# Reordering loads, statistics, evictions and bias sums in a conditioned linear-attention block on eight cores

## The diff under test

It gives several instruction lists another order. In the DMA queue Wq and the two broadcast rows come ahead of the turns of z, and each load of x pairs 6 and 7 has its place between turns. TensorE makes the size sum of Wk, and turns z tiles 2 and 3, ahead of the third fp32 chunk; it makes the size sum of Wq after product (2, 1), and the bias product after (3, 0) instead of (2, 3). VectorE takes statistics 3 before the scale of Wk, statistics 6 and 7 and the sizes of Wq ahead of the maxima, and sums the bias columns earlier. ScalarE makes the late pairs 4, 5 and 6 ahead of the evictions of k, evicts the turned q before it splits wo, and leaves the first eight high_s to VectorE. GpSimd adds gate times bias to the residual after wo_lo.

```diff
@@ -203,7 +203,7 @@
             kmax_done m_step m_ready exp_done eh_ready el_ready s_step s_ready_k s_diag_ready rs_ready g_group g_bank
             gT_act gT_dve ctx_done ctx_ready
             q_done q_kept qmax_done qsub_done qexp_done qsum_done qinv_done qnorm_done qT_done qT_ready
-            y_done y_stats y_aggr y_step ystat_ready n_act n_dve n_turned s_ready sh_ready sl_ready
+            y_done y_stats y_aggr y_step ystat_ready n_act n_dve n_turned s_ready sh_ready sh_act sl_ready
             o_done gob_ready xg_ready fin_ready stored""".split()
         S = {n: ctx.enter_context(nc.semaphore(n)) for n in names}
         wk_in = [ctx.enter_context(nc.semaphore(f"wk_in{j}")) for j in range(C)]
@@ -258,13 +258,15 @@
                 sp.dma_start(raw_a[:, j, :], chunked(Wk)[:, j, :]).then_inc(wk_in[j], 16)
             for g in range(NO, NO + RING):
                 load_x(g)
-            for t in range(TG, LATE):
-                turn_z(t)
             sp.dma_start(raw_b[:, :, :], chunked(Wq)).then_inc(S["wq_in"], 16)
-            load_x(6)
-            load_x(7)
             sp.dma_start(gate_row[:, :], as_row(cond).broadcast_to([P, D])).then_inc(S["gate_in"], 16)
             sp.dma_start(gob_row[:, :], as_row(out_b).broadcast_to([P, D])).then_inc(S["outb_in"], 16)
+            turn_z(4)
+            turn_z(5)
+            load_x(6)
+            turn_z(6)
+            turn_z(7)
+            load_x(7)
             for t in range(LATE, 2 * NP):
                 turn_z(t)
 
@@ -379,6 +381,7 @@
 
             pool.wait_ge(S["z_ready"], 2 * NO)
             pool.wait_ge(S["zh_dve"], 2 * NO)
+            pool.wait_ge(S["wo_lo"], 1)
             gate_residual()
             root_y(0, 0, 1)
             root_y(1, 1, 2)
@@ -489,39 +492,33 @@
                 keep_z32(0, i)
             make_z(2)
             make_z(3)
-            keep_z32(1, 0)
-            keep_z32(1, 1)
-            keep_k32_first(0)
-            keep_k32_first(1)
-            keep_z32(1, 2)
-            keep_z32(1, 3)
-            keep_k32_first(2)
-            keep_k32_first(3)
+            for i in range(C):
+                keep_z32(1, i)
             make_z(4)
             make_z(5)
-            high_weight_k(2)
+            for j in range(C):
+                keep_k32_first(j)
             make_z(6)
             make_z(7)
+            high_weight_k(2)
             high_weight_k(3)
             keep_k32_second(0)
             keep_k32_second(1)
             late_pair(4)
+            late_pair(5)
+            late_pair(6)
             for h in range(1, GR):
                 for j in range(C):
-                    if (h, j) == (1, 0):
-                        late_pair(5)
                     keep_k(h, j)
-                    if (h, j) == (1, 0):
+                    if (h, j) == (1, 3):
+                        late_pair(7)
+                    elif (h, j) == (2, 1):
                         high_weight_q(0)
                         high_weight_q(1)
-                    elif (h, j) == (1, 1):
-                        late_pair(6)
-                    elif (h, j) == (1, 2):
+                    elif (h, j) == (2, 2):
                         high_weight_q(2)
                         high_weight_q(3)
-                    elif (h, j) == (1, 3):
-                        late_pair(7)
-                    elif (h, j) == (3, 0):
+                    elif (h, j) == (3, 1):
                         keep_bias(0, qb_row[:, :], 1.0)
                     if h == GR - 1 and j > 0:
                         exp_k(j - 1)
@@ -533,16 +530,18 @@
                 elif n == 8:
                     exp_q(2)
                     exp_q(3)
+            keep_qT(0)
+            keep_qT(1)
 
             act.wait_ge(S["silu_t_ready"], 1)
             act.activation(spent[:, :], silu_t[:, 0:1], ACT.Silu)
             for j in range(C):
                 scale_value_weight(j)
+            keep_qT(2)
+            keep_qT(3)
             keep_bias(1, vb_row[:, :], Z_SCALE)
             act.wait_ge(S["scale_ready"], 3)
             act.activation(wo[:, 0, :, :], raw_b[:, :, :], ACT.Identity, scale=top_r[:, 2:3]).then_inc(S["wo_hi"], 1)
-            for t in range(NT):
-                keep_qT(t)
 
             act.wait_ge(S["g_bank"], 1)
             act.activation(gT[:, 0, :], ps[:, G_BANK, :], ACT.Copy).then_inc(S["gT_act"], 1)
@@ -562,7 +561,7 @@
             def high_s(n):
                 act.wait_ge(S["s_ready"], n + 1)
                 act.activation(s_part_of(sT[:, 0, :, :, :], n), s_part_of(s_sb, n), ACT.Copy,
-                               scale=top_r[:, 3:4]).then_inc(S["sh_ready"], 1)
+                               scale=top_r[:, 3:4]).then_inc(S["sh_act"], 1)
 
             def silu_pair(j):
                 act.wait_ge(S["n_turned"], NT)
@@ -574,11 +573,9 @@
             normalise_y(0)
             for j in range(C):
                 silu_tile(0, j)
-                high_s(j)
             normalise_y(2)
             for j in range(C):
                 silu_tile(1, j)
-                high_s(C + j)
             for j in range(C):
                 silu_pair(j)
                 high_s(2 * C + j)
@@ -761,15 +758,11 @@
             high_z(2)
             high_z(3)
             pair_stats(2)
+            pair_stats(3)
             scale_weight(0, inv_k)
             high_weight_k(0)
-            pair_stats(3)
             high_z(4)
             high_z(5)
-
-            dve.wait_ge(S["k32_ready"], C)
-            dve.tensor_tensor(kb_col[:, :], ps[:, K_BANK:K_BANK + C, PT], cols[:, KB:KB + C], ALU.add).then_inc(
-                S["kb_ready"], 1)
             low_z(4)
             low_z(5)
             high_weight_k(1)
@@ -777,6 +770,10 @@
             high_z(7)
             low_z(6)
             low_z(7)
+
+            dve.wait_ge(S["k32_ready"], C)
+            dve.tensor_tensor(kb_col[:, :], ps[:, K_BANK:K_BANK + C, PT], cols[:, KB:KB + C], ALU.add).then_inc(
+                S["kb_ready"], 1)
             low_weight(wk, raw_a, 0, 0, "wk_hi", 1, "wk_lo")
             low_weight(wk, raw_a, 0, 1, "wk_hi", 2, "wk_lo")
             low_weight(wk, raw_a, 0, 2, "wk_hi_act", 1, "wk_lo")
@@ -789,35 +786,35 @@
             dve.wait_ge(S["silu_t_ready"], 1)
             dve.scalar_tensor_tensor(out=silu2[:, :], in0=silu_t[:, :], scalar=1.0, in1=cols[:, CO:CO + C],
                                      op0=ALU.add, op1=ALU.mult).then_inc(S["silu2_ready"], 1)
-
-            PAIR_AT = {(0, 2): 6, (1, 0): 7}
-            for h in range(GR):
-                for j in range(C):
-                    if (h, j) in PAIR_AT:
-                        pair_stats(PAIR_AT[h, j])
-                    column_max(h, j)
-                    if h == GR - 1:
-                        finish_max(j)
-                        if j > 0:
-                            low_e(j - 1)
-                    if (h, j) == (0, 1):
-                        dve.wait_ge(S["wq_in"], 16)
-                        link(size_part(raw_b, 0, C // 2))
-                    elif (h, j) == (0, 3):
-                        link(size_part(raw_b, C // 2, C))
-                        size_weight(1, True)
-                    elif (h, j) == (1, 0):
-                        scale_weight(1, inv_q)
-                    elif (h, j) == (1, 2):
-                        low_weight(wq, raw_b, 1, 0, "wq_hi", 1, "wq_lo")
-                        low_weight(wq, raw_b, 1, 1, "wq_hi", 2, "wq_lo")
-                    elif (h, j) == (2, 0):
-                        low_weight(wq, raw_b, 1, 2, "wq_hi", 3, "wq_lo")
-                        low_weight(wq, raw_b, 1, 3, "wq_hi", 4, "wq_lo")
-                    elif (h, j) == (2, 1):
-                        dve.wait_ge(S["bias_in"], 16)
-                        sum_columns(t_bias[:, 0, :], [raw_b[:, i, :] for i in range(C)], cols[:, NB:NB + C],
-                                    S["t_bias_ready"], row=bias_in_row[0:1, 1, :])
+            pair_stats(6)
+            column_max(0, 0)
+            column_max(0, 1)
+            pair_stats(7)
+            column_max(0, 2)
+            column_max(0, 3)
+
+            dve.wait_ge(S["wq_in"], 16)
+            link(size_part(raw_b, 0, C))
+            size_weight(1, True)
+            for j in range(C):
+                column_max(1, j)
+            scale_weight(1, inv_q)
+            column_max(2, 0)
+            dve.wait_ge(S["bias_in"], 16)
+            sum_columns(t_bias[:, 0, :], [raw_b[:, i, :] for i in range(C)], cols[:, NB:NB + C], S["t_bias_ready"],
+                        row=bias_in_row[0:1, 1, :])
+            column_max(2, 1)
+            column_max(2, 2)
+            low_weight(wq, raw_b, 1, 0, "wq_hi", 1, "wq_lo")
+            low_weight(wq, raw_b, 1, 1, "wq_hi", 2, "wq_lo")
+            column_max(2, 3)
+            low_weight(wq, raw_b, 1, 2, "wq_hi", 3, "wq_lo")
+            low_weight(wq, raw_b, 1, 3, "wq_hi", 4, "wq_lo")
+            for j in range(C):
+                column_max(GR - 1, j)
+                finish_max(j)
```

(46 more changed lines are left out.)

## The program it belongs to

```python
xn = layer_norm(x, norm_g, norm_b)
q = (xn @ Wq + bq).reshape(B, T, H, dh)
k = (xn @ Wk + bk).reshape(B, T, H, dh)
v = (xn @ Wv + bv).reshape(B, T, H, dh)
q = softmax(q, axis=-1)
k = softmax(k, axis=1)
ctx = einsum('bnhd,bnhl->bhdl', k, v)
y = einsum('bnhd,bhdl->bnhl', q, ctx).reshape(B, T, D)
scale, shift = split(silu(emb) @ emb_W + emb_b, 2, axis=-1)
h = layer_norm(y, sn_g, sn_b) * (1.0 + scale) + shift
h = silu(h) @ out_W + out_b
return x + gate_msa * h
```

## Baseline

| | |
|---|---|
| median of 3 executions | 176.68 us (176.4 to 178.05) |
| profiled execution, its own time | 178.43 us |
| span of its slowest core (core 5) | 176.6 us |
| spans of all cores | 171.2 to 176.6 us |
| TensorE busy | 140.7 us (80%) |
| VectorE busy | 111.1 us (63%) |
| ScalarE busy | 81.2 us (46%) |
| GpSimd busy | 37.6 us (21%) |
| chain of waits, by engine | PE 35%, DVE 23%, ACT 18%, DMA 15%, issue 4%, SPq 3% |

### One profiled run, no edit

One profiled execution on the slowest core, in us unless ns is written; L12 is line 12 of the kernel. 1 busy time (PEld: TensorE's weight loads), 2 busy tenths in 40 slices (PEclk: granted clock), 3 DMA queues, 4 the chain that ended last, 5 costly groups with the idle time before them and its releaser, 6 DMA issues.

```text
span 176.6 us, 2072 instructions; the slowest of 8 cores (171.2 to 176.6 us)
## 1 busy us (share of the span) xinstructions
PE 140.7 (80%) x697; PEld 81.4 (46%) x697; DVE 111.1 (63%) x217; ACT 81.2 (46%) x152; POOL 37.6 (21%) x71
## 2 busy tenths in 40 slices
PE   0079988599319970799999999999939999978983
PEld 0058876488203420244444444454415358763442
DVE  0595459924954499415689998748949052376562
ACT  2163098093059930025898590099064011029940
POOL 4376240380735595000000000000000000043000
PEclk9999999789965996579999999999995799999999
DMA  5897007989962498000562669999970000000013
GB/s 134 248 308 266 0 0 137 126 206 290 196 123 37 98 187 158 0 0 0 103 135 49 132 119 247 282 188 266 140 247 0 0 0 0 0 6 0 21 75 143
DMA packets 38863, 20.61 MB, mean 117 GB/s; under 512 B 34211, under 2 KB 34499, under 8 KB 38852
## 3 DMA queue, kind: packets, MB, share of 16 engines
q1 hardware_dynamic: 38800, 20.45, 53.3%
q10 hardware_dynamic: 52, 0.02, 0.1%
HBM read 11.03 MB, written 1.05 MB: 68 GB/s over the span
## 4 chain that ended last, share of the span: by engine, by line
PE 35%; DVE 23%; ACT 18%; DMA 15%; issue 4%; SPq 3%; POOL 1%; ACTq 0%; DVEq 0%; POOLq 0%
PE ps L1044 12%; PE ps L997 7%; DMA zT<-eT 6%; DMA x_ring<-in_x 6%; PE ps L987 5%; ACT raw_a L564 3%; ACT z_sb L404 3%; DMA x_own<-in_x 3%; DVE eT L646 2%; DVE t_bias L656 2%; SPq L238 2%; PE ps L1143 2%; ACT kT L445 2%; DVE k_max L632 2%; ACT kT L559 2%
## 5 line engine op out<-in xcount | busy, mean ns | idle before, releaser
L1044 PE MATMUL ps<-zT,z 128*128 128x512 f16 x192 | 44.5, 392 | 0.2 <-DMA zT<-eT 0.2
L997 PE MATMUL ps<-zT,wk 128*128 128x256 f16 (+1 forms) x192 | 37.6, 364 | 6.8 <-DMA zT<-z 6.8
L997 PEld LDWEIGHTS ps<-zT,wk 128*128 128x128 f16 x192 | 20.6, 108 | 24.4 <-issue 14.0
L1044 PEld LDWEIGHTS ps<-zT,z 128*128 128x128 f16 x192 | 19.3, 101 | 23.6 <-issue 3.2
L632 DVE TENSOR_REDUCE k_max<-kT 128x1 f32<-128x512 f32 x16 | 10.6, 675 | 15.9 <-ACT kT L445 15.9
L355 POOL TENSOR_SCALAR y_var<-y_mv 128x1 f32<-128x1 f32 (+1 forms) x3 | 0.6, 194 | 88.8 <-DVE y_mv L922 88.8
L445 ACT ACTIVATE kT<-ps,inv_k 128x512 f32<-128x512 f32 x12 | 8.1, 682 | 20.7 <-PE ps L997 20.7
L339 POOL TENSOR_TENSOR z<-z_sb,z 128x512 f16<-128x512 f32 x12 | 13.9, 1168 | 7.7 <-ACT z L408 6.2
L465 ACT ACTIVATE eT<-z_sb 128x512 f16<-128x512 f32 x16 | 10.1, 630 | 10.3 <-DMA zT<-eT 9.9
L646 DVE TENSOR_TENSOR eT<-z_sb,eT 128x512 f16<-128x512 f32 x16 | 10.8, 688 | 4.2 <-ACT eT L465 4.2
L404 ACT ACTIVATE z_sb<-x_ring,nmr,root 128x512 f32<-128x512 f32 x12 | 9.6, 822 | 4.4 <-POOL nmr L330 4.4
(11 more groups left out here) (128 smaller groups left out, 208.7 us busy)
## 6 DMA issues: line engine op xcount, KB each, us to landing
x_ring<-in_x SPq DMA_DIRECT2D x6, 512.0 KB, 10.1
raw_a<-in_Wk SPq DMA_DIRECT2D x4, 256.0 KB, 7.0
raw_b<-in_Wq SPq DMA_DIRECT2D x1, 1024.0 KB, 9.0
wv<-in_Wv SPq DMA_DIRECT2D x1, 1024.0 KB, 8.7
raw_b<-in_out_W SPq DMA_DIRECT2D x1, 1024.0 KB, 10.8
raw_a<-in_emb_W SPq DMA_DIRECT2D x1, 1024.0 KB, 6.5
wk<-in_emb_W SPq DMA_DIRECT2D x1, 1024.0 KB, 5.3
out_own<-z_sb SPq DMA_DIRECT2D x3, 256.0 KB, 2.2
```

Of the source, the lines that this page charges most:

```text
L997: return pe.matmul(ps[:, K_BANK + j, first:end], wk[:, s, i, j * P:(j + 1) * P], zT[:, zT_slot(h), sz, i, first:end], start=begins, stop=ends)
L1044: last = pe.matmul(ps[:, G_BANK + c, :], z16[:, t, z, c * P:(c + 1) * P], e[:, s, t % TG, :], start=(t == 0 and n == 0), stop=(t == 2 * NP ...
```

## Timing with the edit

Run time went down by 8.0%.

The changed kernel takes 162.12 us (median of 4 executions, 161.86 to 163.95), the kernel before 176.88 us (4 executions). The ratio is 0.9201, with a 95% interval of 0.9100 to 0.9301: 14.8 us less. Some runs further down fell on a chip that grants TensorE a lower clock, about 0.84 where the first gave 0.97 (the kernel before took 192.2 us there); they are read by their ratio to the kernel before on the same chip, or beside each other.

What follows compares the result with a forecast made beforehand. Between 30 and 86 us TensorE is on the chain but limited by two waits. The terms 13.8 + 2 + 2.5 + 1.2 - 1 = 18.5 us gave 158.2 us, shaded to 159 us, eight in ten between 154.5 and 165.5.

Steps and rivals of the forecast that it cites:

- Loads: K stage: with Wq issued early and load 6 behind turns 4 and 5, third group of k starts about 7.3 us earlier.
- two still stretches of TensorE: Between 30 and 86 us: TensorE waits 4.1 us for transposed z and 6.5 us for the column sum; 13.8 us gained.
- Bias sum: K stage: column sum moves up on VectorE and is read one product later, so the 6.5 us wait goes whole.
- Clock: After each still stretch the granted clock falls to about half for two slices; shorter gaps give 2 us back.
- The turn of q behind the split of wo: Before TensorE turns q at 132.9 us: keep_qT ahead of ScalarE's wo eviction saves some 2.5 us.
- The late residual: GpSimd's residual, moved late, shares time with VectorE's short chain: 1 us lost.
- The tail: Eight high_s leave ScalarE, 3.2 us, but the last statistics come later on VectorE: 1.2 us gained.

## Looking back

### Why the prediction was right, with wrong sizes that cancelled in part

The forecast was 159 us, with a range of 154.5 to 165.5 us; it came to 162.1 us, ratio 0.920. The direction, the main mechanism and the range held. Most terms of the sum had a wrong size, one by a factor of nearly six, and that the sum came close is in part luck.

The main cause of the faster time is that TensorE waits less in the k stage and works there at a higher clock. From the second half of the fp32 products of k to the first product of q its waits fell from 16.1 to 3.4 us and its work from 46.8 to 40.9 us, and q starts at 67.54 us instead of 85.81 us, 18.3 us earlier.

1. Loads. The forecast saw two still stretches of TensorE, 4.1 and 6.5 us; the trace has two more ahead of them, of 2.7 us each. It said that x pair 6, no longer behind Wq, would let GpSimd split tile 11 near 41 us and the third group of k start near 45 us instead of 52.3 us. GpSimd's wait of 5.5 us for the statistics of that pair (which VectorE makes, not GpSimd, as the forecast had it) is gone, tile 11 was split by 39.9 us, and the group started at 44.1 us. But the wait right ahead of the group only shrank from 4.1 to 3.4 us. The 8.2 us are made of 2.7 us by which the first split products of k start earlier, 2.7 us of waiting for the sizes of Wq that went, 1.7 us by which the products ahead run faster, 0.7 us of the wait itself and 0.4 us for the size sum, which moved behind. With the old order of loads put back in the changed kernel the wait ahead of the group was 7.7 us instead of 3.4 us, the group started 4.5 us later, and the time was 4.4 us longer by the medians, 3.5 us by the ratios. With the new loads alone in the kernel before the group started 5.4 us earlier and the time was 4.4 us shorter (ratio 0.975). So the loads are 4.5 to 5.4 us of the 8.2 us; the rest came with the engines' lists.
2. Bias sum. The forecast was that the wait of 6.5 us goes whole. It did. With the sum put back at its old place TensorE waited 6.3 us for it, and the stretch from the first split product of k to q was 9.2 us longer than in the same kernel with the sum early and the residual early; both ran on a chip where the kernel before took 192.2 us.
3. Clock. The forecast counted 13.8 us of waits and 2 us for the granted clock that no longer falls behind them. The waits gave 12.7 us and the work 5.9 us with nothing removed from it, at a mean granted clock of 0.96 instead of 0.84. The split products of k took 33.5 us of TensorE's time instead of 37.6 us and the bias product 1.0 us instead of 2.1 us. The clock's term was too small by almost 4 us.
4. The turn of q behind the split of wo. The forecast was 2.5 us. From the third size sum to the turn of the embedding sums TensorE took 7.0 us instead of 12.5 us: 5.5 us. The 3.2 us wait is gone, and so are the slower products behind it (24 products in 5.3 us, not 7.4 us, and the turn itself in 1.1 us, not 1.9 us), which the forecast had not counted. No run tried this by itself.
5. The late residual, the step that failed. The forecast said that the residual on GpSimd, moved late, "shares time with VectorE's short chain: 1 us lost". GpSimd's two adds of 2.3 us each met two operations of four elements, which then took 2.2 and 2.3 us instead of 0.16 us each, 4.1 us more in all, and TensorE, idle behind them, came back at a lower clock. With the residual put early again the kernel took 153.6 us, where the unedited one took 161.6 us on the same chip; the traces of the slowest cores show 5.7 us of that between the embedding sums and y, and the medians of the eight cores 6.6 us. With the residual put even later, behind the whole chain, the time was that of the early one (169.84 us both, on the chip where the kernel before took 192.2 us), so lateness by itself costs nothing. The Trainium skill, page "SBUF — State Buffer", section "SBUF: two separate sides", says that VectorE and GpSimd share a port pair as an exclusive lock: a VectorE operation with two SBUF inputs and a GpSimd operation that reads SBUF exclude each other, and the one that starts first holds the pair for its whole instruction. The trace agrees: the held operations end at 124.2 and 126.5 us, where GpSimd's adds, 4.64 us from 121.85 us, end. The length of GpSimd's operation, not of VectorE's, set the price.
6. The tail. The forecast was 1.2 us gained from taking eight high_s off ScalarE. From y to the end it takes 23.4 us instead of 23.0 us. In the traces ScalarE stands idle where its work was: the last statistics of y come 6.3 us after y's start on VectorE instead of 5.4 us, ScalarE waits 2.3 us for what follows from them, and its last four silu start 12.4 us after y's start instead of 12.0 us. No run tried this by itself.
7. A further 1.0 us between the embedding sums and y is not the residual's. On the slowest core TensorE has turned the embedding sums by 119.2 us, but VectorE splits wo first, 2.35 us, and reads them at 120.2 us; in the kernel before VectorE was done and waited for them. TensorE turns them right behind VectorE's sum now, which came late: VectorE had waited 3.5 us for a load that it needs. With the residual early the slowest core shows the same (12.7 us for the stretch, a wait of 3.1 us for that load), while the other seven take 11.7 us as in the kernel before. Of the gain of point 4 that part is given back.

Held against the traces: 2.5 us too little for the k stage and 3 us too little for the turn of q stand against some 5 us too little for the loss by the residual, 1.0 us that wasn't counted at all and 1.6 us too much for the tail, so the sum promised 2 us more than the traces gave. The sum before it was rounded up to 159 us was 158.2 us, 3.9 us below what was measured; most of the other 1.9 us is there because the forecast started from a median of 176.7 us and the profiled execution of the kernel before took 178.4 us.

### What to carry to other kernels

Before a long GpSimd operation is moved to a place where GpSimd is idle, look at what VectorE does there: a short operation on the chain pays for the rest of GpSimd's operation, so place it beside a wait of VectorE, or behind the chain. A wait of TensorE can cost more than its length, by the lower clock behind it; here that was a further three to nine tenths of the wait, but nothing where a wait of 3.4 us grew to 7.7 us. Price the end of a wait and not only its length: the third group of k started 8.2 us earlier with almost the same wait ahead of it. When a load is needed by one short step in another engine's list, issue it ahead of the megabyte that nobody needs yet, or issue the megabyte when the queue is empty.

### What the runs showed of the hardware

- A VectorE operation on 128x4 elements took 2.18 to 2.26 us instead of 0.16 us beside a GpSimd add of 128x1024 fp32 (2.3 us), and 0.91 us instead of 0.23 us where only the end of such an add was left. An eviction from PSUM that began in the last 0.5 us of such an add took its usual 0.69 us.
- TensorE's eight 128x128 fp32 products took 2.05 us behind a wait of 4.2 to 5.4 us and 1.14 us behind one of 1.1 us or none.
